# Placing attention operands with on-chip transfers, in a two-layer convolution and mixer kernel

## What was changed

- `qm` and `ks` get a form per pair of windows and half of the heads: 32 rows of channels (two windows times two heads of 8), 64 rows of position terms or identity, and 2 rows for the row maxima, which `ks` answers with ones. 98 rows contract in one f32 matmul of 128 columns; the `pick` matmuls are gone.
- ScalarE first copies the unit's pixels into window order (`win`), so that queries and keys leave PSUM in one activation. Transfers issued by SyncE put them into `qm` and `ks`: 8 for queries and 4 for keys per unit. VectorE's masking is gone.
- Values are projected with the tokens as the stationary operand, so they come out with tokens in partitions; the transposes are gone, and 4 transfers per unit put them into `vt`. The value matmuls have 17 moving columns instead of 34.
- The negated maxima go from ScalarE's copy into rows 96 and 97 of `qm` by two transfers that ScalarE issues.
- The maxima scores of unit u+1 are made in unit u (before: of unit u+2), and the transposes of the maxima after the second half of the weights.
- The order of layer 0's input, statistics and quantisation in the loop is moved by up to one unit; VectorE's row maxima and value rest come earlier in a unit.

```diff
-        qs = sb("qs", [2 * CA, PAIRS * TOK])
-        vs = sb("vs", [128, 2, PAIRS * TOK], bf16)
-        qm = sb("qm", [128, 2, PAIRS, HEADS * TOK])
-        ks = sb("ks", [128, 2, PAIRS, 2 * TOK])
+        win = y[:, 0, PAIRS * 2 * CA:PAIRS * 2 * CA + PAIRS * TOK]
+        qk = y[:, 1, 0:PAIRS * TOK].rearrange("p (n t) -> p n t", n=PAIRS)
+        vh = y[:, 1, PAIRS * TOK:2 * PAIRS * TOK].bitcast(bf16).rearrange("p (r a x) -> p r a x", r=2, a=2)
+        qm = sb("qm", [128, 2, PAIRS, 2, 128])
+        ks = sb("ks", [128, 2, PAIRS, 2, 128])
...
# SyncE
+            def place_qk(u, img):
+                r = u % 2
+                eng.wait_ge(act_qk.sem, act_qk.now(img, u + 1))
+                if u >= 2:
+                    eng.sem_inc(sp_gate, 1)
+                    eng.wait_ge(pe_st.sem, pe_st.now(img, 2 * u - 2))
+                for hp in range(2):
+                    for s in range(2):
+                        row = s * CA + hp * 16
+                        eng.dma_start(ks[s * 16:s * 16 + 16, r, :, hp, s * TOK:(s + 1) * TOK],
+                                      qk[64 + row:64 + row + 16, :, :]).then_inc(k_in[r].sem, 16)
+                        for h in range(2):
+                            eng.dma_start(qm[s * 16 + h * HC:s * 16 + (h + 1) * HC, r, :, hp, h * TOK:(h + 1) * TOK],
+                                          qk[row + h * HC:row + (h + 1) * HC, :, :]).then_inc(q_in[r][hp].sem, 16)
+            def place_v(u, img):
+                r = u % 2
+                eng.wait_ge(dve_v.sem, dve_v.now(img, u + 1))
+                if u >= 2:
+                    eng.sem_inc(sp_gate, 1)
+                    eng.wait_ge(pe_pv.sem, pe_pv.now(img, 2 * u - 2))
+                for b in range(2):
+                    for s in range(2):
+                        eng.dma_start(vt[s * 64:(s + 1) * 64, r, :, :, s, 1:1 + CA]
+                                      .rearrange("p a (t b) c -> p a t b c", b=2)[:, :, :, b, :],
+                                      vh[b * 64:(b + 1) * 64, r, :, :]
+                                      .rearrange("p a (t s c) -> p a t s c", t=4, s=2)[:, :, :, s, :])\
+                           .then_inc(v_in[r].sem, 16)
...
+                    for u in range(UNITS):
+                        if u >= 1 and u + 1 < UNITS and u != MIDDLE + 1:
+                            place_v(u + 1, i)
+                        if u + 2 < UNITS:
+                            place_qk(u + 2, i)
...
# TensorE
-                    nc.tensor.matmul(p[:, 0:512], w_qk[:, :], cols, start=True, stop=True)
-                    nc.tensor.matmul(p[:, 512:1024], w_v[:, :], cols, start=True, stop=True).then_inc(pe_qkv.sem, 1)
+                    nc.tensor.matmul(p[:, 0:512], w_qk[:, :], win, start=True, stop=True)
+                    for t in range(4):
+                        last = nc.tensor.matmul(p[:, 512 + 64 * t:512 + 64 * (t + 1)], win[:, 128 * t:128 * t + 128],
+                                                w_v[:, :], start=True, stop=True)
...
-                        nc.tensor.matmul(o, ks[:, u % 2, 4 * s + a, :], qm[:, u % 2, 4 * s + a, :],
-                                         start=True, stop=False)
                         for hp in range(2):
-                            m = 2 * (2 * (4 * s + a) + hp)
-                            last = nc.tensor.matmul(o[:, hp * 128:(hp + 1) * 128], pick[:, m * TOK:(m + 2) * TOK],
-                                                    mt[:, u % 2, :], start=False, stop=hp == 1)
+                            last = nc.tensor.matmul(p[:, (2 * a + hp) * 128:(2 * a + hp + 1) * 128],
+                                                    ks[0:KROWS, u % 2, 4 * s + a, hp, :],
+                                                    qm[0:KROWS, u % 2, 4 * s + a, hp, :], start=True, stop=True)
...
                     for u in range(UNITS):
-                        eng.wait_ge(act_mt.sem, act_mt.now(i, u + 1))
+                        for wait in placed((m_in[u % 2],), i, u):
+                            eng.wait_ge(*wait)
                         weights(u, 0)
                         if u not in (0, MIDDLE + 1):
                             weigh(u - 1, 1)
-                        if layer0:
-                            input0(INPUT_AT[u])
+                        if u + 1 < UNITS:
+                            scores(u + 1, i, 0)
                         if u + 2 < UNITS:
                             project(u + 2, i, 0)
-                        if u + 2 < UNITS:
-                            maxima(u + 1, i, 0)
                         weights(u, 1)
...
                         if u not in (0, MIDDLE + 1):
                             attended(u - 1)
+                        if u + 1 < UNITS:
+                            maxima(u + 1, i, 0)
                         weigh(u, 0)
-                        if u + 2 < UNITS:
-                            scores(u + 2, i, 0)
-                        if u + 2 < UNITS:
-                            values(u + 2, i, 0)
...
# ScalarE
+                def window(u, img):
+                    if u >= 1:
+                        eng.wait_ge(pe_qkv.sem, pe_qkv.now(img, u))
+                    cols = g2[:, WIN * (u // 2):WIN * (u // 2 + 1), 64 * (u % 2):64 * (u % 2) + 64]
+                    act(win.rearrange("p (n w k) -> p w n k", n=PAIRS, w=WIN),
+                        cols.rearrange("p w (n k) -> p w n k", n=PAIRS), ACT.Copy).then_inc(act_win.sem, 1)
...
                 def maxima(u, img, nxt):
                     eng.wait_ge(pe_mt.sem, pe_mt.now(img, u + 1))
-                    act(mt[0:4 * PAIRS, u % 2, :], slots.get("mt", u, nxt)[0:4 * PAIRS, 0:128], ACT.Copy,
+                    if u >= 1:
+                        for wait in placed((m_in[(u - 1) % 2],), img, u - 1):
+                            eng.wait_ge(*wait)
+                    act(mt[:, :], slots.get("mt", u, nxt)[0:4 * PAIRS, 0:128], ACT.Copy,
                         scale=-1.0).then_inc(act_mt.sem, 1)
+                    eng.wait_ge(act_mt.sem, act_mt.now(img, u + 1))
+                    for s in range(2):
+                        eng.dma_start(qm[CHAN + s:CHAN + s + 1, u % 2, :, :, :].rearrange("p n a x -> p (n a) x"),
+                                      mt[16 * s:16 * s + 16, :]).then_inc(m_in[u % 2].sem, 16)
...
# VectorE
-                    for h in range(HEADS):
-                        last = v.tensor_scalar(qm[0:64, u % 2, :, h * TOK:(h + 1) * TOK], q, head[:, h:h + 1], None,
-                                               ALU.mult)
```

More of the change, by code:

```diff
@@ L39 @@
 EPS = 1e-5
[L41 to L44, removed]
+INPUT_AT = [range(2 * u, 2 * u + 2) if u < 4 else range(0) for u in range(UNITS)]
+STAT_AT = {4: 0, 5: 1}
+ABS_AT = [{6: range(0, 2), 7: range(2, 5), 8: range(5, 8)}.get(u, range(0)) for u in range(UNITS)]
 CONV_AT = [range(u - 7, u - 6) if 9 <= u < 15 else range(0) for u in range(UNITS)]
-SMALL = ("pv", "ot", "mt", "vt", "stat")
+SMALL = ("pv", "ot", "mt", "stat")
 MIDDLE = UNITS // 2
 PI_BELOW = 3.1415925
-CLEARS = 9
-LOADS = 85
+CLEARS = 8
+LOADS = 80
+CHAN, KROWS = 96, 98
+VW = 2 + CA
+PVS = PVW + 1
 f32, bf16, i32 = mybir.dt.float32, mybir.dt.bfloat16, mybir.dt.int32
@@ L247, in build, with placed @@
         small = [ctx.enter_context(nc.psum_tensor(f"small{n}", [128, 512], f32)) for n in range(2)]
+        def placed(sems, img, u):
+            return [(s.sem, s.now(img, s.per // PAIRS * (u // 2 + 1))) for s in sems]
         def plan_section(layer1, layer0):
@@ L470, in _ @@
                 for p in range(PAIRS):
-                    load(qm[64:128, r, p, :], d["pos_t"])
-                    load(ks[64:128, r, p, :], d["c_eye2"])
+                    load(qm[CA:CHAN, r, p, :, :].rearrange("p a x -> p (a x)"), d["pos_t"])
+                    load(ks[CA:KROWS, r, p, :, :].rearrange("p a x -> p (a x)"), d["c_keys"])
             assert n[0] == 16 * LOADS, n[0] // 16
[L475 to L481, removed]
-                    for s in range(2):
-                        w0 = s * HALF + 8 * j
-                        dst = piece[:, j % 2, :].rearrange("p (w s c) -> p w s c", w=8, s=2)[:, :, s, :]
-                        eng.dma_start(dst, d["x"][n, :, w0:w0 + 8, :]).then_inc(x_in[j % 2].sem, 16)
@@ L487, in _, with pixels @@
-            image(0)
-            with eng.Fori(0, B - 1) as i:
-                image(i + 1)
+            def pixels(j, n):
+                if j >= 2:
+                    eng.wait_ge(pe_t1.sem, pe_t1.now(n, j - 1))
+                else:
+                    eng.wait_ge(pe_f1.sem, pe_f1.before(n, 4))
+                for s in range(2):
+                    w0 = s * HALF + 8 * j
+                    dst = piece[:, j % 2, :].rearrange("p (w s c) -> p w s c", w=8, s=2)[:, :, s, :]
+                    eng.dma_start(dst, d["x"][n, :, w0:w0 + 8, :]).then_inc(x_in[j % 2].sem, 16)
@@ new lines, in program @@
+            def program(i, layer1, layer0, slots):
+                n = i + 1
+                if layer0:
+                    pixels(0, n)
```

(43 more changed lines are left out.)

263 lines of the change are left out of this document (101 added, 162 removed).

## The program it belongs to

```python
# layer 0
x = x + conv3x3(quantise3(min(1, |groupnorm(x)|)), sign(W) * mean|W|) + b
# layer 1, g = groupnorm(x)
qkv = einsum('bnc,dc->bnd', windows(g[..., :32]), w_qkv) + b_qkv
q, k, v = heads(split(qkv))
sim = einsum('bhic,bhjc->bhij', q * 8 ** -0.5, k) + pos_emb
x1 = einsum('bhij,bhjc->bhic', softmax(sim), v)
fre = rfft2(g[..., 32:])                     # amplitude and phase scaled per channel
x2 = |irfft2(amp' * exp(i * pha'))|
x = x + concat([x1, x2]) @ proj_w.T + proj_b
```

## Where the time went without the edit

| | before |
|---|---|
| time, median of 3 | 12122.53 us (12120.55 to 12124.58) |
| span of the profiled execution | 12127.2 us |
| TensorE matmul / weight load busy | 83% / 63% |
| VectorE busy | 69% |
| ScalarE busy | 60% |
| GpSimd busy | 26% |
| transfer queue q1 | 539536 packets, 5.6% of 16 engines |
| chain that ended last | issue 34%, PE 30%, DVE 16%, ACT 10%, POOL 8% |

### Profiler output for the unedited kernel

One profiled execution on the slowest core, in us unless ns is written; L12 is line 12 of the kernel. 1 busy time (PEld: TensorE's weight loads), 2 busy tenths in 40 slices (PEclk: granted clock), 3 DMA queues, 4 the chain that ended last, 5 costly groups with the idle time before them and its releaser, 6 DMA issues.

```text
span 12127.2 us, 234845 instructions
## 1 busy us (share of the span) xinstructions
PE 10076.8 (83%) x93442; PEld 7659.3 (63%) x93442; DVE 8382.0 (69%) x12233; ACT 7232.8 (60%) x12225; POOL 3142.1 (26%) x1549
## 2 busy tenths in 40 slices
PE   5888888888888888888888888888888888888887
PEld 4666666666666666666666666666666666666666
DVE  5677676676766767767667677676776766767666
ACT  4556665566655666555665556665566655666555
POOL 1222222232222322222222222232222222322223
PEclk9999999999999999999999999999999999999999
DMA  1100111001110011100111100111001110011100
GB/s 37 29 15 15 29 29 29 18 13 29 29 29 21 9 29 29 29 25 5 29 29 29 29 8 22 29 29 29 15 15 29 29 29 16 15 29 29 29 15 15
DMA packets 614470, 287.81 MB, mean 24 GB/s; under 512 B 544656, under 2 KB 547728, under 8 KB 613264
## 3 DMA queue, kind: packets, MB, share of 16 engines
q1 hardware_dynamic: 539536, 136.91, 5.6%
q10 hardware_dynamic: 73728, 134.25, 2.9%
HBM read 136.87 MB, written 134.22 MB: 22 GB/s over the span
## 4 chain that ended last, share of the span: by engine, by line
issue 34%; PE 30%; DVE 16%; ACT 10%; POOL 8%; ACTq 1%; SPq 0%; DVEq 0%; DMA 0%; POOLq 0%
PE large L692 7%; POOL pr L1395 5%; DVE qm L1242 5%; PE large L768 4%; ACT vt L912 3%; PE large L532 3%; DVE bn L1123 2%; PE large L630 2%; PE large L683 2%; PE large L696 2%; ACT pr L967 1%; PE large L553 1%; DVE g L1283 1%; DVE mx L1224 1%; PE large L543 1%
## 5 line engine op out<-in xcount | busy, mean ns | idle before, releaser
L1395 POOL TENSOR_TENSOR pr<-pr 128x1024 bf16<-128x1024 f32 x1024 | 2019.9, 1973 | 6724.1 <-ACT pr L967 6711.3
L692 PE MATMUL large<-qm,ks 128*128 128x256 f32 x8192 | 2733.8, 435 | 87.1 <-issue 87.1
L1242 DVE TENSOR_SCALAR qm<-qs,head 64x512 f32<-64x512 f32 x2048 | 1477.2, 779 | 998.2 <-PE large L696 736.7
L967 ACT ACTIVATE pr<-large 128x1024 f32<-128x1024 f32 x1024 | 1050.4, 1026 | 1503.2 <-PE large L696 1489.7
L692 PEld LDWEIGHTS large<-qm,ks 128*128 128x128 f32 x8192 | 1361.3, 209 | 140.0 <-issue 118.1
L1224 DVE TENSOR_REDUCE mx<-large 128x16 f32<-128x1024 f32 x1024 | 1206.5, 1220 | 311.7 <-PE large L630 297.8
L630 PE MATMUL large<-ks,qm 128*128 128x128 bf16 x8192 | 680.4, 241 | 886.6 <-issue 454.8
L912 ACT ACTIVATE vt<-small 64x128 bf16<-64x128 bf16 x4096 | 1117.1, 273 | 292.1 <-PE small L664 202.7
L696 PEld LDWEIGHTS large<-mt,pick 128*128 128x128 bf16 x8192 | 843.6, 103 | 682.0 <-issue 114.5
L696 PE MATMUL large<-mt,pick 128*128 128x128 bf16 x8192 | 1176.7, 227 | 0.0
L630 PEld LDWEIGHTS large<-ks,qm 128*128 128x128 bf16 x8192 | 571.3, 108 | 941.0 <-issue 845.0
(11 more groups left out here) (137 smaller groups left out, 18938.9 us busy)
## 6 DMA issues: line engine op xcount, KB each, us to landing
gfo<-x SPq DMA_DIRECT2D x512, 256.0 KB, 3.9
out<-planes ACTq DMA_DIRECT2D x512, 256.0 KB, 2.2
qm<-pos_t SPq DMA_DIRECT2D x16, 64.0 KB
ks<-c_eye SPq DMA_DIRECT2D x16, 32.0 KB
xt<-L_conv_W SPq DMA_DIRECT2D x2, 144.0 KB
dft_h<-c_dft_h SPq DMA_DIRECT2D x1, 128.0 KB
inv_h<-c_inv_h SPq DMA_DIRECT2D x1, 128.0 KB
w_p<-proj_t SPq DMA_DIRECT2D x8, 2.0 KB
```

Source lines behind the costliest of these rows:

```text
L692: nc.tensor.matmul(o, ks[:, u % 2, 4 * s + a, :], qm[:, u % 2, 4 * s + a, :], start=True, stop=False)
L967: act(pr[:, s, :, :], slots.get("st", 2 * u + s)[:, :].rearrange("p (a n) -> p a n", a=4), ACT.Exp)\
L1242: last = v.tensor_scalar(qm[0:64, u % 2, :, h * TOK:(h + 1) * TOK], q, head[:, h:h + 1], None, ALU.mult)
L1395: eng.tensor_tensor(w.bitcast(bf16)[:, 0::2], w, w.bitcast(bf16)[:, 1::2], ALU.subtract)\
```

## On the chip

The kernel now needs 10.1% more time.

The changed kernel took 13346.01 us (13324.91 to 13356.43, 4 runs) against 12122.08 us for the kernel before on the same chip: 1.1007 times the time, interval 1.0991 to 1.1022. It is 1224 us slower, where about 950 us less was forecast.

What follows compares the result with a forecast made beforehand. TensorE, busy for 83% of the span, was taken as what most units of the loop wait for; 0.5 + 0.4 + 0.1 + 0.8 + 0.25 - 1.1 = 0.95 ms less gave 11,170 us, range 10,500 to 12,050.

Steps and rivals of the forecast that it cites:

- TensorE gets 1 ms less to do: In the unit loop, TensorE work removed: 0.5 ms on weights, 0.38 ms on value transposes, about 0.1 ms on the projection.
- 0.5 for the weights: Per window pair, two 128x128 f32 calls of 0.24 us replace 0.67 us: about 1 us per unit, 0.5 ms in 512 units.
- 0.4 for the value transposes: The value transposes on TensorE disappear, saving 0.38 ms, entered in the sum as 0.4 ms.
- 0.1 for the projection: The projection on TensorE gives about 0.1 ms less.
- The idle time ahead of the maxima scores goes: Of TensorE's 886.6 us idle there, 0.8 ms goes, as VectorE's masking disappears and the scores move one unit later.
- The maxima's transfer gives back 1.1 ms: Ahead of the next unit's weights, the maxima's transfer adds 2.5 us idle in some 14 units of each image, 1.1 ms.
- Less work around the start of an image saves 0.25 ms: Fewer ScalarE and VectorE steps around the start of an image give perhaps 0.25 ms.
- The rival, placement transfers queueing on one queue: Sixteen placement transfers a unit queue; queries and keys 3 us late in 14 units of 32 images: 12,500 us; slower 0.14.

## Review

### Why the kernel became slower, and what of the prediction failed

**The main cause.** The forecast was 950 us less, 11,170 us; the kernel took 13346.01 us, 1224 us more than the 12122.08 us before. The change made two rounds of the loop over units longer than the 16 us that a unit took before, both about 17 us, and they run side by side. One goes through the row maxima: scores of the next unit, VectorE's maxima, a transpose and a copy that stand behind the attended values, a transfer (issue 1.2 us for two, landing 2.1 us), next unit's weights; it took 17.2 us in the unit that was looked at. The other goes through the placement: after a unit's weights SyncE issues twelve transfers for queries and keys at 0.7 us each, 8.9 us in all, and only when they have landed can the next maxima scores run; it took 16.8 us in a unit of the kernel that didn't wait for the maxima. With the wait for the maxima and their two rows taken away alone the kernel took 13359.11 us, with the placement alone taken away 13185.26 us, and with both 12718.11 us. So 628 of the 1224 us hang on the two together. With the maxima merely made earlier, and nothing left out, TensorE's wait for them fell from 1183.9 to 254.0 us, its wait for the queries rose from 9.0 to 1088.3 us and that for GpSimd from 154.1 to 783.6 us, and the time was 13395.78 us.

**The rest, about 595 us, is placed but not explained.** The time from the first weights of a unit to those of the next, mean over the images, in us:

| | before | changed | without both rounds |
|---|---|---|---|
| units 0 to 7 | 129.8 | 137.5 | 126.5 |
| unit 8 and the middle | 62.6 | 63.3 | 65.1 |
| units 9 to 14 | 98.2 | 114.5 | 108.0 |
| unit 15 and the part between two images | 83.6 | 96.9 | 94.1 |

In units 0 to 7 the whole loss goes with the two rounds: without both, these units are 3.3 us faster than before, while with the wait for the maxima alone taken away they took 142.6 us and with the placement alone taken away 142.1 us. The rest lies in units 9 to 14 (9.8 us an image) and around the change of image (10.5 us). What TensorE waits for most in the kernel without both rounds is GpSimd (580.3 us), ScalarE's exponentials ahead of the projection (523.0 us) and the attended values (508.4 us). The granted clock was still 0.852 there, and the weights took 2574.7 us, against 2239.9 us in the changed kernel with fillers; no run put fillers into the kernel without the rounds, so what the low clock costs in the rest is open. Moving VectorE's step of the spectrum within a unit changed the time by +590 us in one place and by -103 us in another (that one with the maxima made early); making the maxima early changed it by nothing clear (+22 us). Which single move of the order costs the 513 us that were still left after the second of these moves wasn't found; the change's order without its transfers was not tried on the kernel before.

**TensorE gets 1 ms less to do (forecast: 0.5 for the weights, 0.4 for the value transposes, 0.1 for the projection): the first step that failed.** Only the transposes went as forecast (383.1 us). The weights took 2968.2 us, 234 us more than the 2733.8 us before, and the projection 1373.1 us instead of 1081.4 us, 292 us more. The sum for the weights was also smaller than its own prices give: 0.67 less 0.48 us a pair, in 4096 pairs, is 0.8 ms and not 0.5 ms. The price of a new weight call at the full clock was right, 0.24 us forecast and 0.25 us seen (2.00 us for 8 calls). But they ran at a mean of 0.36 us, as the granted clock over the whole run went from 0.942 to 0.838 of full speed, and TensorE was busy 10425.3 us, 349 us more than before. The two levels of the clock are 2.4 and 1.2 GHz; the weights took 3.78 us at a granted clock of 0.50 after a pause of 2.5 us, where they took 2.00 us at 1.00 straight behind 5.9 us of unbroken work. When ten filler matmuls a unit filled that pause, the clock was 0.926, the weights fell by 728 us and the kernel took 13109.52 us, 236 us less. The Trainium skill, TensorE: Matmul & The Clock Gate, section What's actually happening, has this as a gate whose "default state is throttled, and activity releases the throttle"; the run with the fillers agrees, clock 0.838 without and 0.926 with them.

**The idle time ahead of the maxima scores goes (forecast 0.8 ms).** It did, from 886.6 to 72.4 us. But idle time of an engine is taken off the sum only if nothing else ends later. Here other waits came in: besides those for the maxima, 666.1 us ahead of the value matmuls (39.5 us before) and 261.4 us ahead of the projection (30.4 us before). TensorE was idle 869 us more in all.

**The maxima's transfer gives back 1.1 ms.** The size was met (1183.9 us in 480 waits, 2.5 us each, as forecast), and it wasn't the price: taken away alone it returned nothing. The Trainium skill, DMA: Bandwidth & Descriptors, section Anatomy of one DMA, gives about 2 us as the fixed part of a transfer issued by GpSimd; those issued here by ScalarE and SyncE landed after 2.1 us, near it.

**Less work around the start of an image saves 0.25 ms.** The opposite: unit 15 and the part between two images went from 83.6 to 96.9 us, 13.3 us an image or about 0.4 ms. The placement of units 0 and 1 (24 issues for queries and keys, 8 for values) runs one behind the other there, and ScalarE's copies for the transform wait for it (84.1 us of the run), because they share the tile in which queries, keys and values lie. That is the smaller part: with the placement taken away this part still took 96.2 us, and with both rounds gone 94.1 us. What lengthens it is open.

**The rival, placement transfers queueing on one queue, at 12,500 us.** It named one of the two rounds, with the wrong size and place. It isn't the landing of small pieces that takes the time (2.1 us for keys, 3.0 us for values, forecast by the 3.9 us of the input), but SyncE's issues before it. And the placement alone wasn't what was added to the maxima: with it taken away only 161 us came back.

**The sum itself was the error.** It added the savings and costs of TensorE, as if every unit were bound by TensorE's work, and it put the placement at nothing, with no term for SyncE's 8.9 us of issues a unit. Here a unit lasted as long as its longest round through several engines. The path of the placement's round could be drawn from the order before the run: weights, twelve issues, landing, scores, projection, weights. Its length could not be read from the trace before: two output issues took 0.84 us there, so twelve would have been put at 5.0 us, and the round at some 13 us (an estimate, with the other 7.9 us as measured), below the 16 us of a unit.

### What to carry to other kernels

When a copy by an engine is replaced by many small transfers, count the issues on the queue that makes them, one behind the other, and draw the round that leads from their trigger back to it. Time such an issue first: here it took 0.7 us, where the output issues of the kernel before took 0.42 us. Compare the round with the time of an iteration, not with the bandwidth. Look for a second round of the same length before trusting a wait in the profile: a wait of 1184 us was worth nothing here until the other was gone as well. Then measure an iteration stage by stage in the kernel with both gone, as that shows where the rest lies. A saving on TensorE counts at the clock that the new pauses leave.

### What the runs showed of the hardware

- The median issue on SyncE took 0.63 us for keys (32 KB in 128 pieces), 0.69 us for queries (16 KB in 64 pieces) and 0.65 us for values (32 KB in 512 pieces): eight times the pieces in twice the bytes made it no longer. The input transfers on the same queue, 256 KB each, took 0.44 us. A few issues took more than 1 us.
- Fillers on TensorE, 1.2 ms of matmuls whose results are thrown away, made the kernel 236 us faster.
- The transfers moved 2.3 million packets instead of 0.6 million, most of them under 512 bytes, and the placement queue's share of the transfer engines only rose from 5.6% to 18.6%: by that share the transfer engines were not what was short.
